# A two-layer graph network: the chain for finished nodes in halves, its normalisation on VectorE, and 125-partition stores in two parts

## The edit

In `node` of edge_phase0, the reciprocal, its spreading over 96 rows by TensorE and the product with it are done for each half of a stretch (125 columns) apart, in two PSUM banks. x + ln_b is made before the product rather than after the projection. The epsilon is given to ScalarE's square root as a bias instead of being added by VectorE. The normalisation, till now a VectorE step for the bias and two ScalarE steps, is one VectorE instruction a half. The turned x1 is copied by halves; w_kvq is multiplied for k and v of both halves first, for q after; k and v of the second half are copied by VectorE. edge_phase1 has the same normalisation. Its GpSimd waits for the stored T1 inside its loop instead of ahead of it. Stores from 125 partitions to T1, QT, DT and the output are two DMAs, of 112 and of 13 partitions, and DT is stored in two cuts instead of three.

```diff
@@ statistics: the step that adds EPS is gone
-    ins.then_inc(st_done, 1)
-    dve.wait_ge(st_done, count + 2)
-    dve.tensor_scalar(dev, mean_var[:, :, 1], EPS, None, ALU.add).then_inc(asked, 1)
+    ins.then_inc(asked, 1)
@@ edge_phase0, scalar, node
-                act.activation(dev_root[n][:, :], dev[n][:, :], ACT.Sqrt).then_inc(root[n], 1)
+                act.activation(dev_root[n][:, :], mean_var[n][:, :, 1], ACT.Sqrt, bias=s.eps[0:NP, 0:1]).then_inc(root[n], 1)
             if k == 5:
-                act.wait_ge(scaled, wi + 1)
                 for h in range(HALF):
-                    ins = act.activation(x1_w[:, h, :], v2[:, h, :], ACT.Identity,
-                                         scale=inv_dev[1][:, h:h + 1], bias=bias[:, h:h + 1])
-                ins.then_inc(normed, 1)
+                    act.wait_ge(x1_turned, wi * 2 + (h + 1))
+                    act.activation(s.x1_t[0:D, h * NP:(h + 1) * NP], ps_x1[h][0:D, 0:NP], ACT.Copy).then_inc(x1_copied, 1)
...
-                for h in range(HALF):
-                    ins = act.activation(kv[:, h, :], ps_k[h][0:NP, 0:2 * D], ACT.Copy)
-                ins.then_inc(kv_copied, 1)
...
+                act.activation(kv[:, 0, :], ps_k[0][0:NP, 0:2 * D], ACT.Copy).then_inc(kv_copied, 1)
             if k == 7:
-                act.wait_ge(kv_copied, wi + 1)
-                act.dma_start(window_of(d.T1, w), kv[:, :, :].rearrange("q h e -> q (h e)")).then_inc(s.kv_stored, 16)
+                act.wait_ge(kv_copied, wi * 2 + 3)
+                for q0, q1 in bands(NP):
+                    act.dma_start(window_of(d.T1, w)[q0:q1], kv[q0:q1, :, :].rearrange("q h e -> q (h e)")).then_inc(s.kv_stored, 16)
+                act.wait_ge(z_done, wi * 2 + 2)
+                act.activation(q_t[:, :, 0, :], ps_q, ACT.Copy, scale=1.0 / float(np.sqrt(D1)))
+                act.activation(q[:, :, :], ps_q, ACT.Copy, scale=1.0 / float(np.sqrt(D1))).then_inc(q_copied, 1)
@@ edge_phase0, tensor, node
-                pe.matmul(ps_t[0:D, 0:CW], s.sel0[D:ACC0, :], d_inv[D:ACC0, :], start=True, stop=True).then_inc(spread_done, 1)
+                for h in range(HALF):
+                    pe.wait_ge(inv_done, wi * 2 + (h + 1))
+                    pe.matmul(ps_inv[h][0:D, 0:NP], s.sel0[D:ACC0, :], d_inv[D:ACC0, h * NP:(h + 1) * NP],
+                              start=True, stop=True).then_inc(spread_done, 1)
...
-                    ins = pe.matmul(ps_k[h][0:NP, 0:3 * D], s.x1_t[:, h * NP:(h + 1) * NP], s.w_kvq[:, :],
+                    pe.wait_ge(x1_copied, wi * 2 + (h + 2))
+                    pe.matmul(ps_k[h][0:NP, 0:2 * D], s.x1_t[:, h * NP:(h + 1) * NP], s.w_kvq[:, 0:2 * D],
+                              start=True, stop=True).then_inc(k_done, 1)
+                for h in range(HALF):
+                    ins = pe.matmul(ps_q[:, h, :], s.x1_t[:, h * NP:(h + 1) * NP], s.w_kvq[:, 2 * D:3 * D],
@@ edge_phase0, vector, node
-                dve.scalar_tensor_tensor(out=bias[:, :], in0=mean_var[1][:, :, 0], scalar=-1.0, in1=inv_dev[1][:, :],
-                                         op0=ALU.mult, op1=ALU.mult).then_inc(scaled, 1)
+                for h in range(HALF):
+                    ins = dve.tensor_scalar(x1_w[:, h, :], v2[:, h, :], mean_var[1][:, h, 0:1], inv_dev[1][:, h:h + 1],
+                                            ALU.subtract, ALU.mult)
+                ins.then_inc(normed, 1)
             if k == 7:
+                dve.wait_ge(s.kv_stored, wi * STORED + STORED)
+                dve.wait_ge(k_done, wi * 2 + 2)
+                held(dve, nobody)
+                dve.tensor_copy(kv[:, 1, :], ps_k[1][0:NP, 0:2 * D]).then_inc(kv_copied, 1)
@@ edge_phase1, gpsimd
-        pool.wait_ge(s.kv_stored, p_all * (z.NW * 16) + 16)
-        pool.sem_inc(s.pool_go, 1)
+        stored = pool.snap(p_all * (z.NW * STORED) + STORED)
         with pool.Fori(0, p_all) as p:
             base = pool.snap(p * z.G)
             for g in range(z.G):
+                if g == 0:
+                    pool.wait_ge(s.kv_stored, stored)
+                    pool.sem_inc(s.pool_go, 1)
```

More of the change, by code:

```diff
@@ L111, in bands @@
     return [(a, b) for a, b in ((0, n // 16 * 16), (n // 16 * 16, n)) if b > a]
+STORED = 16 * len(bands(NP))
 def window_rows(table, a, b):
@@ L403, in vector @@
         dve.memset(s.acc[0][:, :], 0.0).then_inc(s.ones_set, 1)
+        dve.memset(s.eps[:, :], EPS).then_inc(s.ones_set, 1)
         dve.wait_ge(w_turned, 1)
@@ L658, in window_of, with statistics @@
     return rows[:, bass.ds(w, 1), :].rearrange("q o e -> q (o e)")
-def statistics(dve, v, stats, mean_var, st_done, nobody, count, dev, asked):
+def statistics(dve, v, stats, mean_var, st_done, nobody, count, asked):
     for h in range(HALF):
@@ L699, in edge_phase0 @@
     ps_k = s.bank[2:4]
+    ps_x1 = [ps_t, ps_k[1]]
+    ps_inv = [ps_t, ps_k[0]]
+    ps_q = ps_t[0:NP, CW:CW + HALF * D].rearrange("q (h e) -> q h e", e=D)
     ps_own = ps_acc[:, 2 * P:4 * P]
@@ L707, in edge_phase0 @@
     mean_var = [sb(f"mean_var_{n}_", [NP, HALF, 2]) for n in range(2)]
-    dev = [sb(f"dev_{n}_", [NP, HALF]) for n in range(2)]
     dev_root = [sb(f"dev_root_{n}_", [NP, HALF]) for n in range(2)]
     inv_dev = [sb(f"inv_dev_{n}_", [NP, HALF]) for n in range(2)]
-    bias = sb("bias", [NP, HALF])
     x1_w = sb("x1_w", [NP, HALF, D])
@@ L733, in edge_phase0 @@
     root = [sem(f"root_{n}_") for n in range(2)]
-    scaled, normed, x1_turned, x1_copied, k_done, q_copied, q_split, nobody = (
-        sem("scaled"), sem("normed"), sem("x1_turned"), sem("x1_copied"), sem("k_done"), sem("q_copied"),
+    normed, x1_turned, x1_copied, k_done, q_copied, q_split, nobody = (
+        sem("normed"), sem("x1_turned"), sem("x1_copied"), sem("k_done"), sem("q_copied"),
         sem("q_split"), s.nobody)
@@ L761, in sync @@
         regs = [sp.alloc_register(f"row_at0_{k}") for k in range(RING)]
-        cuts = sorted({0, min(2, z.NW), z.NW // 3, z.NW})
+        cuts = sorted({0, z.NW // 2, z.NW})
         sp.wait_ge(split_done, 3)
         for a, b in zip(cuts[:-1], cuts[1:]):
-            sp.dma_start(d.DT[3 * CW * a:3 * CW * b, :].rearrange("(w q h c) e -> q w (h c e)", q=NP, h=HALF, c=3),
-                         d_tab[:, HALF * a:HALF * b, :, :].rearrange("q (w h) c e -> q w (h c e)", h=HALF)
-                         ).then_inc(d_stored, 16)
+            for q0, q1 in bands(NP):
+                sp.dma_start(d.DT[3 * CW * a:3 * CW * b, :].rearrange("(w q h c) e -> q w (h c e)", q=NP, h=HALF, c=3)[q0:q1],
+                             d_tab[q0:q1, HALF * a:HALF * b, :, :].rearrange("q (w h) c e -> q w (h c e)", h=HALF)
+                             ).then_inc(d_stored, 16)
         sp.wait_ge(s.prep, 8)
@@ L771, in sync @@
         sp.wait_ge(s.par_more, 16 * 13)
-        sp.wait_ge(d_stored, 16 * (len(cuts) - 1))
+        sp.wait_ge(d_stored, 16 * (len(cuts) - 1) * len(bands(NP)))
         def slot(k, it, p, base, rounds, has):
@@ L811, in node @@
             if k == 6:
[L812 to L816, removed]
-                held(act, nobody)
-                for h in range(HALF):
-                    ins = act.activation(kv[:, h, :], ps_k[h][0:NP, 0:2 * D], ACT.Copy)
-                ins.then_inc(kv_copied, 1)
@@ L821, in node @@
[L821 to L824, removed]
-            if k == 7:
-                act.wait_ge(kv_copied, wi + 1)
-                act.dma_start(window_of(d.T1, w), kv[:, :, :].rearrange("q h e -> q (h e)")).then_inc(s.kv_stored, 16)
+                act.wait_ge(s.kv_stored, wi * STORED + STORED)
@@ new lines, in node @@
+                act.wait_ge(s.q_stored, wi * STORED + STORED)
+                act.wait_ge(k_done, wi * 2 + 1)
+                held(act, nobody)
+                act.activation(kv[:, 0, :], ps_k[0][0:NP, 0:2 * D], ACT.Copy).then_inc(kv_copied, 1)
+            if k == 7:
+                act.wait_ge(kv_copied, wi * 2 + 3)
+                for q0, q1 in bands(NP):
+                    act.dma_start(window_of(d.T1, w)[q0:q1], kv[q0:q1, :, :].rearrange("q h e -> q (h e)")).then_inc(s.kv_stored, 16)
+                act.wait_ge(z_done, wi * 2 + 2)
+                act.activation(q_t[:, :, 0, :], ps_q, ACT.Copy, scale=1.0 / float(np.sqrt(D1)))
+                act.activation(q[:, :, :], ps_q, ACT.Copy, scale=1.0 / float(np.sqrt(D1))).then_inc(q_copied, 1)
@@ L828, in node @@
                 act.wait_ge(q_split, wi * 3 + 3)
-                act.dma_start(window_of(d.QT[0:3 * z.N, :], w, 3), q_t[:, :, :, :].rearrange("q h c e -> q (h c e)")).then_inc(s.q_stored, 16)
+                for q0, q1 in bands(NP):
+                    act.dma_start(window_of(d.QT[0:3 * z.N, :], w, 3)[q0:q1],
+                                  q_t[q0:q1, :, :, :].rearrange("q h c e -> q (h c e)")).then_inc(s.q_stored, 16)
         def passed(p, at, wi):
-            act.wait_ge(s.kv_stored, wi * 16 + 32)
@@ L833, in passed @@
-            act.wait_ge(s.q_stored, wi * 16 + 32)
```

(88 more changed lines are left out.)

## The computation

```python
# layer 0 (W, att_src, att_dst, proj_W, ln_g, ln_b)
h = (x @ W).reshape(N, 4, 24)
e = leaky_relu(a_src[src] + a_dst[dst], 0.2)
e = exp(e - segment_max(e, dst)[dst])
out = segment_sum(e / segment_sum(e, dst)[dst] * h[src], dst) + gat_bias
z = x + out @ proj_W.T + proj_b
x = layernorm(x + ln_g * (z - mean(z)) / sqrt(var(z) + 1e-5) + ln_b)
# layer 1 (Wq, Wk, Wv, We with biases), 8 heads of 12
score = (K[src] * Q[dst] / sqrt(12) * (edge_attr @ We + be)).sum(-1)
score = exp(clip(score, -5, 5))
h_out = segment_sum(V[src] * score, dst) / (segment_sum(score, dst) + 1e-6)
x = layernorm(x + h_out)
```

## The kernel as it stood

| what | before |
|---|---|
| median of 3 runs | 2136.62 us (2136.06 to 2136.95) |
| the profiled execution | 2136.23 us, its span 2134.4 us |
| GpSimd (POOL) busy | 1579.1 us, 74% of the span |
| VectorE (DVE) busy | 1396.4 us, 65% |
| TensorE (PE) busy | 1477.9 us, 69%, mean granted clock 0.511 |
| ScalarE (ACT) busy | 561.5 us, 26% |
| chain that ended last | POOL 64%, issue 22%, DMA 5%, DVE 4%, PE 3% |

### One profiled run, no edit

One profiled execution on the slowest core, in us unless ns is written; L12 is line 12 of the kernel. 1 busy time (PEld: TensorE's weight loads), 2 busy tenths in 40 slices (PEclk: granted clock), 3 DMA queues, 4 the chain that ended last, 5 costly groups with the idle time before them and its releaser, 6 DMA issues.

```text
span 2134.4 us, 36779 instructions
## 1 busy us (share of the span) xinstructions
PE 1477.9 (69%) x8165; PEld 1325.6 (62%) x8165; DVE 1396.4 (65%) x4351; ACT 561.5 (26%) x1626; POOL 1579.1 (74%) x1669
## 2 busy tenths in 40 slices
PE   7554444444444444444469999999999999999997
PEld 6554334343343343343368888888888888888886
DVE  5676665666666566566566776676776776777676
ACT  3123223223223223223221222222222222222222
POOL 7677777777777777777557777777777777777775
PEclk8555555555555555555555555555555555555555
DMA  7443333333333333333256555556555555555553
GB/s 164 85 84 74 81 72 75 80 74 75 80 73 74 79 74 74 79 74 73 57 141 150 146 153 150 150 148 151 145 153 151 149 149 151 148 150 150 146 153 91
DMA packets 232224, 241.69 MB, mean 113 GB/s; under 512 B 99245, under 2 KB 205005, under 8 KB 232173
## 3 DMA queue, kind: packets, MB, share of 16 engines
q0 software_dynamic: 66560, 126.07, 26.2%
q1 hardware_dynamic: 154087, 103.22, 19.2%
q10 hardware_dynamic: 11525, 11.88, 1.7%
HBM read 227.04 MB, written 13.96 MB: 113 GB/s over the span
## 4 chain that ended last, share of the span: by engine, by line
POOL 64%; issue 22%; DMA 5%; DVE 4%; PE 3%; POOLq 1%; DVEq 1%; ACT 0%; SPq 0%; PEldq 0%; ACTq 0%; PEld 0%
POOL room_t L1119 33%; POOL got L756 31%; DMA got<-T,idx 2%; DMA room_t<-T,idx 2%; PE bank L307 1%; PE bank L873 1%; DVE msg L992 0%; DMA x_sb<-in_x_dram 0%; DVE got L1258 0%; DVE got L1254 0%; DVE sc_a L1261 0%; PE bank L374 0%; DVE msg L1290 0%; PE bank L298 0%; POOLq L1116 0%
## 5 line engine op out<-in xcount | busy, mean ns | idle before, releaser
L1119 POOL DMA_INDIRECT room_t<-T,idx x832 | 786.7, 945 | 278.1 <-issue 273.6
L756 POOL DMA_INDIRECT got<-T,idx x800 | 759.3, 949 | 248.4 <-issue 233.2
L873 PE MATMUL bank<-hot,msg 128*100 128x40 f32 x1664 | 323.1, 370 | 484.4 <-DVE msg L992 484.4
L873 PEld LDWEIGHTS bank<-hot,msg 128*100 128x100 f32 x1664 | 293.1, 282 | 501.0 <-DVE msg L992 501.0
L1214 PE MATMUL bank<-w_e,attr_t 97*128 97x96 f32 x1664 | 413.9, 430 | 13.2 <-DVE got L1258 10.0
L1214 PEld LDWEIGHTS bank<-w_e,attr_t 97*128 97x128 f32 x1664 | 375.3, 330 | 29.6 <-issue 29.2
L1224 PE MATMUL bank<-hot,msg 128*104 128x40 f32 x1664 | 324.9, 371 | 37.4 <-DVE msg L1290 33.7
L1224 PEld LDWEIGHTS bank<-hot,msg 128*104 128x104 f32 x1664 | 307.8, 290 | 63.9 <-DVE msg L1290 63.4
L1254 DVE TENSOR_TENSOR got<-room_t,bank 128x384 f32<-128x384 f32 x208 | 115.3, 554 | 238.7 <-DMA room_t<-T,idx 238.2
L1200 PE MATMUL bank<-cst,room_e 128*96 128x128 f32 x832 | 222.0, 422 | 8.4 <-ACTq L1146 6.5
L1152 ACT ACTIVATE bank<-sc_c 128x32 f32<-128x32 f32 x208 | 41.8, 201 | 662.7 <-DVE sc_c L1265 631.6
(11 more groups left out here) (162 smaller groups left out, 1735.0 us busy)
## 6 DMA issues: line engine op xcount, KB each, us to landing
dst_b<-REL SPq DMA_DIRECT2D x416, 120.0 KB
room_e<-in_edge_attr_dram SPq DMA_DIRECT2D x208, 192.0 KB
room_t<-T,idx POOLq DMA_INDIRECT x832
got<-T,idx POOLq DMA_INDIRECT x800
T<-kv ACTq DMA_DIRECT2D x25, 187.5 KB
win<-QT SPq DMA_DIRECT2D x208, 22.5 KB
QT<-q_t ACTq DMA_DIRECT2D x25, 140.6 KB
win<-DT SPq DMA_DIRECT2D x208, 1.9 KB
```

Source lines behind the costliest of these rows:

```text
L756: pool.indirect_dma_start(got[:, g % RING, j, :], None, d.T0, bass.IndirectOffsetOnAxis(ap=s.idx[:, g, j:j + 1], axis=0)).then_inc(gathere ...
L873: ins = pe.matmul(ps_acc[0:ACC0, 0:WIN], msg[:, n % PAR, j, :], hot[:, n % HOTS, j, :], start=(j == 0), stop=(j == QUAD - 1))
L1119: pool.indirect_dma_start(got[:, g % RING, j, :], None, d.T1, bass.IndirectOffsetOnAxis(ap=s.idx[:, g, j:j + 1], axis=0)).then_inc(gathere ...
```

## A guess before measuring

GpSimd's gathers were taken to bound both edge phases, so only its idle places count: about 4.0 us between phases, 0.7 and 0.3 us at the end, less 0.3 us, 4.7 us in sum. Forecast 2131.9 us, 2129.0 to 2135.0 us 8 times in 10.

## Timing with the edit

Change in run time: -0.24%.

The changed kernel takes 2131.42 us against 2135.88 us in the same comparison (medians of 14 runs each); the ratio is 0.9976, 95% interval 0.9967 to 0.9985, so 5.1 us less (3.2 to 7.0); the two medians differ by 4.5 us.

A forecast was written before the change was run, and what follows sets the result against it.

The forecast's parts named there:

- The end: After the last gather: epsilon and bias steps go and VectorE normalises, 0.7 us; the last store gives 0.3 us.
- the store and the wait: Between the phases: better spread store of k and v, 0.4 us; wait inside the loop hiding issue, 0.77 us.
- The chain: Node work between the two phases' gathers, from reciprocal to multiplication and copies, shorter by 2.8 us.
- Halving the reciprocal and its product: Between the phases: reciprocal cut in two, its second half's spreading and product half as long, about 0.7 us less.
- the epsilon and x + ln_b: Between the phases: the epsilon step and x + ln_b leave the chain, about 0.4 us less.
- The normalisation and turning: Between the phases, normalisation to multiplication with w_kvq: two VectorE instructions and copies by halves, some 0.7 us shorter than 1.99 us.
- the multiplication and the copies: Between the phases: 192 columns before the store make 1.5 us for 2.30 us; copying on two engines saves about 0.2 us.
- The split store: Between the phases: the 3.23 us store, spread better, may lose 0.4 us net of its second issue.
- the split output store: At the kernel's end: the last store, after the y step, may give 0.3 us.
- Disturbance of the gathers: A deduction of 0.3 us from the predicted gain.
- the way to a slower kernel: New VectorE instructions hold up gathers every turn: 40 ns on eight gathers adds about 16 us, for 2148 us; slower 0.06.

## Looking back

### Why the prediction was right, and where its terms were not

The main cause of the measured outcome, 5.1 us less (3.2 to 7.0), is the shorter chain of the last stretch between the two edge phases, where GpSimd stands idle: with that chain alone put into the kernel of before, the idle stretch fell from 25.00 to 22.30 us and the kernel took 3.4 us less (1.5 to 5.3). In the changed kernel it is 22.42 us. The end gives 0.9 us more in the trace, and some 1.5 us come from gathers that VectorE disturbs less.

The prediction said that GpSimd's gathers bound both phases and that only the stretch between them and the end would count. That held, but for the gathers' disturbance. Its 2131.9 us, 4.7 us below the 2136.62 us known then, came out at 2131.4 us. That it came so close is in part luck: the store and the wait gave 0.9 us less than forecast, and the gathers gave 1.5 us where the prediction had taken 0.3 us off.

- **The chain, 2.8 us predicted, 2.49 us measured.** Halving the reciprocal and its product gave 0.42 us for 0.7: spreading it takes TensorE 1.43 us in two halves where it took 1.14 us in one, and VectorE waits for the second. From the projection to the normalisation 0.67 us went, of which the prediction had priced 0.4 us for the epsilon and x + ln_b. In the traces they gave some 0.34 us: the two epsilon steps took 0.21 us each, but ScalarE's square root with a bias tile takes 0.30 us where it took 0.20 us. The bias step of the second normalisation gave 0.20 us more, and 0.13 us came from idle time of VectorE: 0.56 us between the reciprocal of the first deviation and its use fell to 0.04 us, while the wait ahead of the first mean and variance grew from 0.14 to 0.51 us. What causes these waits was not tried. The normalisation and turning gave 0.46 us for 0.7, the multiplication and the copies 0.94 us for 1.0. With k, v and q multiplied together again, that last step grew back by 0.65 us.
- **The store and the wait in the loop, 1.2 us predicted, 0.34 us measured: the step that failed.** The prediction took the 0.77 us of issue ahead of the first gather for entry into the loop, which a wait inside would hide. It stands between the last wait and the gather in all five kernels whose chain of waits runs through it, with the wait ahead of the loop or inside. With the wait ahead of the loop the gather started 1.06 us after the store had landed, with the wait inside 0.98 us after, both with whole stores. So the move is worth some 0.1 us.
- **The split store itself was priced too low, its cost not seen.** From the issue of the store to the first gather it took 4.29 us with a whole store and 3.23 us with a split one where nothing else held the gather. But the split issues take ScalarE 0.77 us where one took 0.28 us, ahead of q's copies, and VectorE waits for those. That comes up twice. In the stretch of nodes before the last, VectorE's work for q stands ahead of the last reciprocal: from the last gather's end to that reciprocal it is 6.3 to 6.4 us in the three runs with split stores and 5.84 us in both runs with the new chain and whole stores (6.15 us before). In the last stretch it makes VectorE late for the second phase, and in the changed kernel the count that VectorE raises there releases the first gather, not the store. With that count raised by GpSimd the stretch fell from 22.42 to 21.64 us. So the split gains 1.06 us, loses 0.56 us ahead of the chain and 0.72 us to a new wait, 0.2 us more than it gains: with whole stores the stretch was 22.20 us.
- **The end, 1.0 us predicted, 0.90 us measured:** 0.42 us by the normalisation for 0.7, 0.48 us by the split output store for 0.3. Nothing follows that store, so nothing takes its gain.
- **Disturbance of the gathers had the wrong sign.** The prediction took 0.3 us off, and named as the way to a slower kernel that the new VectorE instructions would hold up the gathers. For that slower way, 40 ns on eight gathers a turn, it had added 16 us, which comes out only with the turns of both phases (51); in the first phase alone it would be 8 us. After, 23 gathers started during the new normalisation of one SBUF tile and two scalars, and they took 0.944 us in the mean, none of them over 0.97 us. The instructions that slow gathers run beside have two SBUF tiles of 125x192 as inputs and were there before; they now meet fewer gathers. Of the first phase's gathers, 43 and 46 took over 0.97 us in the two runs with the chain of before, 20 to 34 in the five with the new one, and they were too long by 4.4 us before and by 1.4 to 3.4 us with the new chain, 2.9 us in the changed kernel. That the chain moved these instructions to other moments of the turn is the likely reason; which part of it did was not tried.

### What to carry to other kernels

Where an engine that sets the pace stands idle for a hand-over, price the chain to it step by step; here four steps that fell by 0.4 to 0.9 us made up most of the fall of the idle stretch. When a chain's last link is made faster, look for the second thing that the waiting engine waits for: a count raised by an engine that still has work of its own to do took 0.7 of the 1.06 us that a faster store gave. A second DMA issue costs the issuing engine time, here 0.77 us for two where one took 0.28 us; to put it behind work that others wait for, or on an engine with nothing to do, is the next thing to try and was not tried here.

### What the runs showed that was not expected

A store from 125 partitions kept the 16 DMA engines busy to about a third, split in two up to twice that. Near the end nothing else moves, so the store of the output is seen by itself: the mean busy share of the 16 DMA engines in 40 slices of 2125 to 2136 us, in tenths, before and then after.

```profile
DMA  0000000000000000000000000003231000000000
```

```profile
DMA  0000000000004610000000000000000000000000
```

As one DMA it moves 0.10 MB over four slices of 0.275 us at a share of 0.3 and less; as 112 and 13 partitions over three, at up to 0.6 in the middle one. The Trainium skill, page "DMA: Bandwidth & Descriptors", section "Why a DMA increments its semaphore by 16 and not by 1", says that a transfer runs on the largest number of engines up to 16 that divides the slowest dimension of both its sides, which would be 5 of 16 for 125 partitions and 16 for 112. The share of 0.3 agrees with 5 of 16.

The kernel's start varies by 5 us from run to run, most of it by TensorE's clock. After a busy stretch at the full 2.4 GHz the granted clock fell to half, 1.2 GHz, between 30 and 42 us in every profile, while the tables are still being made; when it came back differed. Stages of TensorE after, and then with VectorE's count raised by GpSimd (window, length, busy us, granted clock, DMA share, GB/s):

```profile
42.00:50.00 8.00, 8.00 (x40) 0.50 0.69 109
50.00:58.00 8.00, 7.88 (x52) 0.71 0.21 44
```

```profile
42.00:50.00 8.00, 8.00 (x61) 0.80 0.62 94
50.00:58.00 8.00, 3.71 (x32) 0.84 0.28 51
```

In the second run TensorE did 61 matmuls where it did 40, the first index rows were asked for at 55.82 us instead of 60.84 us, and GpSimd's stall ended at 87.13 us instead of 92.24 us. Some 1.1 us of that lead were there before these stages: the last series of products with w_x began at 40.32 us instead of 41.44 us. In the seven profiles the clock came back near 45 us, near 49 us and, five times, between 53 and 55 us, and the index rows were asked for at 55.8, at 58.0 and at 60.6 to 61.4 us in the same order. The two early ones, with GpSimd's count and with k, v and q together, differ from the changed kernel in nothing of this part. So it is 5 us by chance as far as the edits go, as much as the change is worth.

The gathers' own pace varies as well. In the run with only the end changed and in the one with whole stores, the usual gather took 0.947 us in the first phase and 0.949 us in the second, 3 ns more than in the other five. Over 1,600 gathers that is some 4 to 5 us: the second phase's gathers alone, from the first to the last, took 1041.3 and 1041.8 us there and 1038.8 to 1039.2 us in the others. The edits of these two kernels stand in kernels of the usual pace too, and the cause was not found. Single runs of this kernel cannot be compared by their time, only by the stretches that the change touches.
